# Turning the second product of every third unit around in a mixture-of-experts kernel

### Which function is being tuned?

```python
gates = softmax(xf @ Wg.T)                     # 4096 tokens, 8 experts
topw, topi = top_k(gates, 2)
C = int(round(2 * T * 1.05 / E))               # 1075 places for each expert
buf = zeros((E, C + 1, 256)).at[e_ord, pos].add(xf[tok_ord])[:, :C]
h = gelu(einsum('ecd,edh->ech', buf, W1) + b1, approximate=False)   # 256 -> 1024
y = einsum('ech,ehd->ecd', h, W2) + b2                              # 1024 -> 256
out = x + sum over the two choices of topw * y[expert, place]
```

### What does the change do?

In the third unit of seven experts (not of the eighth), `down_across` holds tiles of W2 still (128 x 128) and moves the unit's 308 hidden rows through them. That gives y with the features on the partitions, in two halves; ScalarE copies both to SBUF (`copy_across`), and six transpositions (`turn_back`) at the end of the step bring them back to rows, in banks that belonged to `ps_y[2]` and `ps_turn`. The bias, the scaling and the scatter-adds of these units all stand behind that. On GpSimd the three gathers of each step, in every unit, now stand together ahead of the step's three scatter-adds.

```diff
--- before.py
+++ after.py
@@ -92,6 +92,7 @@
         ps_xT, ps_score, ps_att, ps_place, ps_table = bank[0], (bank[1], bank[6]), bank[3:5], bank[5], bank[7]
         ps_pT, ps_count, ps_zeros = bank[2][:, 0:P], bank[2][:, P:2 * P], bank[2][:, 2 * P:4 * P]
         ps_up, ps_turn, ps_y = bank[0:3], bank[3:5], bank[5:8]
+        ps_back = (ps_y[2], ps_turn[1], ps_turn[0])
 
 
         ident = sb("ident", [P, P])
@@ -212,6 +213,7 @@
         h_f32 = sb("h_f32", [P, 3, UT * P])
         h_hi = [sb(f"h_hi{i}", [P, HC, UT * P], F32R) for i in range(2)]
         h_lo = [sb(f"h_lo{i}", [P, HC, UT * P], F32R) for i in range(2)]
+        yT = sb("yT", [P, KD, UT * P])
         y_sum = sb("y_sum", [P, UT, D])
         y_out = sb("y_out", [P, UT, D])
 
@@ -269,6 +271,7 @@
         unit_token_made, gate_copied = sem("unit_token_made"), sem("gate_copied")
         turned, in_hi_made, in_lo_made = sem("turned"), sem("in_hi_made"), sem("in_lo_made")
         up_made, gelu_made, h_hi_made, h_lo_made = sem("up_made"), sem("gelu_made"), sem("h_hi_made"), sem("h_lo_made")
+        yT_made, yT_copied = sem("yT_made"), sem("yT_copied")
         down_made, y_summed, y_ready, y_added = sem("down_made"), sem("y_summed"), sem("y_ready"), sem("y_added")
 
 
@@ -322,6 +325,10 @@
 
         def unit_cols(u):
             return (UT - 1) * P + tile_rows(u, UT - 1)
+
+        def is_across(u, last):
+
+            return u % UE == UE - 1 and not (last and u == BODY - 1)
 
         assert B == 4
         routed = []
@@ -527,9 +534,9 @@
                     pool.wait_ge(turned, unit + 1)
                     pool.wait_ge(gate_copied, unit + 1)
                     unit_tokens(it, u + 3)
+                    for j in range(UT):
+                        gather(it, u + 3, j)
                 for j in range(UT):
-                    if more:
-                        gather(it, u + 3, j)
                     n_rows, tile = token_rows(u, j), UT * unit + j
                     pool.wait_ge(y_ready, tile + UT + 1)
 
@@ -687,6 +694,11 @@
                     input_high(0, 1)
                 gelu(0, 0, c)
 
+            def copy_across(it, u, half):
+                e, N = 2 * it + u // UE, unit_cols(u)
+                act.wait_ge(yT_made, KD * e + half + 1)
+                act.copy(yT[:, half, 0:N], ps_y[half][:, 0:N]).then_inc(yT_copied, 1)
+
             def scale(it, u, j):
                 unit, m = BODY * it + u, tile_rows(u, j)
                 act.wait_ge(y_added, 16 * (UT * unit + j + 1))
@@ -705,6 +717,18 @@
                         gelu(it, u + 1, c)
                         if c == 5 and u + 2 < BODY:
                             input_high(it, u + 2)
+                    return
+                if is_across(u, last):
+                    for c in range(HC):
+                        gelu(it, u + 1, c)
+                        if c == 4:
+                            copy_across(it, u, 0)
+                        if c == 5:
+                            input_high(it, u + 2)
+                        if c == 6:
+                            copy_across(it, u, 1)
+                    for j in range(UT):
+                        scale(it, u, j)
                     return
                 for c in range(HC):
                     if not last or u + 1 < BODY:
@@ -1054,14 +1078,14 @@
                 dve.wait_ge(h_hi_made, HC * unit + c + 1)
                 dve.tensor_tensor(h_lo[u % 2][:, c, 0:N], h_f32[:, chunk % 3, 0:N], h_hi[u % 2][:, c, 0:N].bitcast(F32), ALU.subtract).then_inc(h_lo_made, 1)
 
-            def add_bias(it, u, j):
+            def add_bias(it, u, j, across=False):
                 unit, par, m = BODY * it + u, (u // UE) % 2, tile_rows(u, j)
                 tile = UT * unit + j
                 if u % UE == 0 and j == 0:
                     dve.wait_ge(b2_in[par], 16 * (it + 1))
                 dve.wait_ge(down_made, tile + 2)
                 dve.wait_ge(y_ready, tile + 1)
-                dve.tensor_tensor(y_sum[0:m, j], ps_y[j][0:m, 0:D], b2_wide[0:m, par], ALU.add).then_inc(y_summed, 1)
+                dve.tensor_tensor(y_sum[0:m, j], (ps_back if across else ps_y)[j][0:m, 0:D], b2_wide[0:m, par], ALU.add).then_inc(y_summed, 1)
 
             input_low(0, 0)
             for c in range(HC):
@@ -1082,6 +1106,7 @@
 
                     for j in range(UT):
                         add_bias(it, u, j)
+                late = is_across(u, last) or (last and BODY - 4 < u < BODY - 1)
                 for c in range(HC):
                     if more:
                         hidden_high(it, u + 1, c)
@@ -1092,16 +1117,19 @@
                             w1_low(e + 1, par, c // 2)
                         if u % UE == 1:
                             w2_low(e + 1, par, c // 2)
-                    if c == 2 and not (last and BODY - 4 < u < BODY - 1):
+                    if c == 2 and not late:
                         add_bias(it, u, 0)
-                    if c == 5 and not (last and BODY - 4 < u < BODY - 1):
+                    if c == 5 and not late:
                         add_bias(it, u, 1)
                     if c == 6 and (not last or u + 2 < BODY):
                         input_low(it, u + 2)
                 if more:
                     hidden_low(it, u + 1, HC - 1)
-                if not (last and BODY - 4 < u < BODY - 1):
+                if not late:
                     add_bias(it, u, 2)
+                if is_across(u, last):
+                    for j in range(UT):
+                        add_bias(it, u, j, True)
 
             steps_of_part3(dve, step3)
 
@@ -1289,6 +1317,8 @@
                 unit, ring = BODY * it + u, u % 3
                 pe.wait_ge(rows_in[ring], 16 * UT * (2 * it + u // 3 + (ring > 0)))
                 pe.wait_ge(in_lo_made, KD * unit)
+                if u % UE == UE - 1:
+                    pe.wait_ge(y_summed, UT * (unit - 1))
                 for k in range(KD):
                     for j in range(UT):
                         m = tile_rows(u, j)
@@ -1334,6 +1364,35 @@
                     if c == HC - 1:
                         ins.then_inc(down_made, 1)
 
+            def down_across(it, u, part):
+
+                unit, N, e, par = BODY * it + u, unit_cols(u), 2 * it + u // UE, (u // UE) % 2
+                for q in range(KD * part, KD * (part + 1) if part < HC - 2 else KD * HC):
+                    half, c = q // HC, q % HC
+                    to, cut = ps_y[half][:, 0:N], slice(half * P, (half + 1) * P)
+                    if c == 0:
+                        pe.wait_ge(y_summed, UT * unit + half + 1)
+                    if half == 0:
+                        pe.wait_ge(h_lo_made, HC * unit + c + 1)
+                    hi, lo = (h[u % 2][:, c, 0:N] for h in (h_hi, h_lo))
+                    pe.matmul(to, w2_hi[par][:, c, cut], hi, start=(c == 0), stop=False)
+                    pe.matmul(to, w2_lo[par][:, c, cut], hi, start=False, stop=False)
+                    ins = pe.matmul(to, w2_hi[par][:, c, cut], lo, start=False, stop=(c == HC - 1))
+                    if c == HC - 1:
+                        ins.then_inc(yT_made, 1)
+
+            def turn_back(it, u):
+
+                unit, e = BODY * it + u, 2 * it + u // UE
+                pe.wait_ge(yT_copied, KD * (e + 1))
+                pe.wait_ge(y_summed, UT * (unit + 1))
+                pe.wait_ge(in_lo_made, KD * (unit + 3))
+                for j in range(UT):
+                    m = tile_rows(u, j)
+                    for half in range(KD):
+                        ins = pe.transpose(ps_back[j][0:m, half * P:(half + 1) * P], yT[:, half, j * P:j * P + m], ident[:])
+                    ins.then_inc(down_made, 1)
+
             keep_warm(48)
             for j in range(UT):
                 pe.wait_ge(first_in[j], 16)
@@ -1358,6 +1417,16 @@
                         if c == HC // 2 and u + 2 < BODY:
                             turn(it, u + 2)
                     return
+                if is_across(u, last):
+
+                    for c in range(HC):
+                        up(it, u + 1, c)
+                        if c == HC // 2:
+                            turn(it, u + 2)
+                        if c < HC - 1:
+                            down_across(it, u, c)
+                    turn_back(it, u)
+                    return
                 for c in range(HC):
                     if not last or u + 1 < BODY:
                         up(it, u + 1, c)
```

### What does the profiler show before the change?

One profiled execution on the slowest core, in us unless ns is written; L12 is line 12 of the kernel. 1 busy time (PEld: TensorE's weight loads), 2 busy tenths in 40 slices (PEclk: granted clock), 3 DMA queues, 4 the chain that ended last, 5 costly groups with the idle time before them and its releaser, 6 DMA issues. The chain is left out here.

```text
span 541.7 us, 11283 instructions
## 1 busy us (share of the span) xinstructions
PE 507.6 (94%) x3575; PEld 480.0 (89%) x3577; DVE 315.8 (58%) x880; ACT 256.4 (47%) x629; POOL 267.8 (49%) x308
## 2 busy tenths in 40 slices
PE   6999875999999999999999999999999999999990
PEld 5877643599999999999999999999999999999990
DVE  6578867846655565556655555664666456653440
ACT  3789976234453454344444434453444435433230
POOL 8367644071454545446454564455455446553332
PEclk9999985599999999999999999999999999999997
DMA  7746333153534345324522542246243423222221
GB/s 214 242 146 210 104 132 120 40 147 116 122 71 101 59 118 120 52 45 120 134 43 34 136 118 44 44 126 136 38 86 82 125 40 50 51 41 27 31 27 18
DMA packets 41788, 50.27 MB, mean 93 GB/s; under 512 B 6167, under 2 KB 37495, under 8 KB 41743
## 3 DMA queue, kind: packets, MB, share of 16 engines
q0 software_dynamic: 14944, 18.05, 20.1%
q1 hardware_dynamic: 25439, 31.18, 18.0%
q10 hardware_dynamic: 1360, 0.53, 0.4%
HBM read 32.14 MB, written 17.59 MB: 92 GB/s over the span
## 5 line engine op out<-in xcount | busy, mean ns | idle before, releaser
L538 POOL DMA_INDIRECT out_dram<-y_out,unit_token x72 | 124.8, 1734 | 187.3 <-ACT y_out L695 91.7
L682 ACT ACTIVATE h_f<-bank,b1T 128x384 f32<-128x384 f32 (+1 forms) x192 | 105.7, 555 | 128.4 <-PE bank L1314 121.7
L1050 DVE CAST h_hi<-h_f 128x384 fp32r<-128x384 f32 (+1 forms) x192 | 69.7, 363 | 163.0 <-ACT h_f L682 160.4
L1331 PE MATMUL bank<-w_hi,h_hi 128*128 128x256 f32 (+1 forms) x576 | 164.4, 285 | 0.1
L1333 PE MATMUL bank<-w_hi,h_lo 128*128 128x256 f32 (+1 forms) x576 | 162.3, 282 | 0.0
L1332 PE MATMUL bank<-w_lo,h_hi 128*128 128x256 f32 (+1 forms) x576 | 162.2, 282 | 0.0
L1310 PE MATMUL bank<-in_hi,w_hi 128*128 128x384 f32 (+1 forms) x384 | 125.5, 327 | 0.1
L1314 PE MATMUL bank<-in_lo,w_hi 128*128 128x384 f32 (+1 forms) x384 | 125.3, 326 | 0.0
L1311 PE MATMUL bank<-in_hi,w_lo 128*128 128x384 f32 (+1 forms) x384 | 125.2, 326 | 0.0
L1332 PEld LDWEIGHTS bank<-w_lo,h_hi 128*128 128x128 f32 (+1 forms) x576 | 104.7, 182 | 0.7
L1331 PEld LDWEIGHTS bank<-w_hi,h_hi 128*128 128x128 f32 (+1 forms) x576 | 104.5, 181 | 0.8 <-DVE h_lo L1055 0.3
(11 more groups left out here) (164 smaller groups left out, 548.9 us busy)
## 6 DMA issues: line engine op xcount, KB each, us to landing
w_raw<-in_L_ffn_W_dram SPq DMA_DIRECT2D x16, 1024.0 KB, 6.3
rows_scratch<-rows SPq DMA_DIRECT2D x8, 528.0 KB
out_dram<-x SPq DMA_DIRECT2D x16, 256.0 KB
x_sb<-in_x_dram SPq DMA_DIRECT2D x15, 256.0 KB, 3.3
out_dram<-y_out,unit_token POOLq DMA_INDIRECT x72, 4.1
b_wide<-in_L_ffn_b_dram SPq DMA_DIRECT2D x8, 128.0 KB, 3.2
gathered<-rows_scratch,unit_token POOLq DMA_INDIRECT x63, 2.9
wq_sb<-in_L_xattn_Wq_dram ACTq DMA_DIRECT2D x1, 256.0 KB, 4.0
```

The source lines that it names most:

```text
L538: pool.indirect_dma_start(out[:, :], bass.IndirectOffsetOnAxis(ap=unit_token[0:n_rows, u, j:j + 1], axis=0), y_out[0:n_rows, j, :], None, ...
L682: act.activation(h_f32[:, chunk % 3, 0:N], ps_up[chunk % 3][:, 0:N], ACT.Gelu, bias=cols(b1T, HC * e + c, 1)).then_inc(gelu_made, 1)
L1050: dve.tensor_copy(h_hi[u % 2][:, c, 0:N], h_f32[:, chunk % 3, 0:N]).then_inc(h_hi_made, 1)
L1331: pe.matmul(to, hi, w2_hi[par][:, c, :], start=(c == 0), stop=False)
```

### What were the times without the change?

| what | value |
|---|---|
| time, median of 3 runs | 543.73 us (543.59 to 543.74) |
| the profiled execution: its own time, its span | 543.47 us, 541.7 us |
| TensorE busy, 130 to 500 us | all of it, granted clock 1.00 |
| TensorE busy, 520 to 541 us | 9.14 us of 21 |
| `down`, line 1331, matmuls with 256 columns | 576, and as many on 1332 and 1333 |
| starts of the last twelve scatter-adds, us | 477.80, 484.75, 489.92, 495.75, 500.40, 504.97, 510.07, 514.71, 520.01, 525.37, 530.00, 534.67 |
| scatter-add, from issue to landing, shortest, median, longest | 3.8, 4.1, 5.9 us |
| one gather on GpSimd, mean; scatter-add, mean | 1.11 us, 1.73 us |
| hidden_low, add_bias, gelu of 384 columns, mean | 0.55, 0.42, 0.56 us |

### Did it help?

The edit cost 1.8% of the run time.

The changed kernel takes 553.82 us (median of 4 runs, 553.38 to 554.53), the kernel before 543.74 us in the same session. The ratio is 1.0183, with a 95% interval of 1.0165 to 1.0200: the change costs 10 us. The profiled execution took 553.8 us, with a span of 552.1 us.

A forecast was written before the change was run, and what follows sets the result against it. TensorE bounds the third stage until about 529 us, then serial scatter-adds set the end. The tail eats the whole 8.1 us gain, and a microsecond or so of GpSimd lateness moves the chain back: 544.8 us, range 541.0 to 549.0.

The forecast's parts named there:

- the serial scatter-adds: At the kernel's end: scatter-adds, each waiting for the landing of the one before, set the end; last start at 534.7 us.
- 8.1 us in all: TensorE's gain over seven turned units, 1.15 us each: matmuls from 8.6 to 6.8 us, less the cost of turning back.
- the predicted 478.5: End in us of the last turned unit's step on TensorE, 8.1 us earlier than 486.6.
- 4.85 us between scatter-adds: Distance taken for the eleven scatter-adds that follow the first start near 481.3 us, putting the last at 534.7 us.
- 4.6 to 5.8: Distances in us claimed between the last twelve scatter-adds of the kernel before; 4.67 us when nothing disturbs them.
- GpSimd gets tight: Gathers at each step's head: GpSimd needs 50.7 us an expert against TensorE's 50.4; about a microsecond of lateness over six experts.
- 50.4 us for TensorE: TensorE's work for one expert in the changed kernel, set against GpSimd's 50.7 us.

### Why was the prediction wrong?

In what follows a turned unit is one whose second product is turned around, and "the twelve" are the last twelve scatter-adds; the last turned unit's three tiles are the first of them. The prediction was 544.8 us, with a range of 541.0 to 549.0; the kernel took 553.8 us. It had named the serial scatter-adds as what sets the end, which the runs bear out, and it put the first of the twelve at 481.3 us and the last at 534.7. They started at 489.63 and 544.90 us.

**The main cause of the 10 us.** A turned unit has all three tiles ready only after its step, where the old order scattered two of them during it, and TensorE's saving, which was to make up for that, didn't reach this point. In the last turned unit that starts the twelve at 489.63 us instead of 477.80. Each scatter-add waits for the one before it to land, so behind that start stands a chain of about 55 us (53.5 to 57.1 us in the ten kernels timed here). With the last turned unit alone turned and none of the six others, the kernel took 552.96 us against 543.6 of before, and GpSimd idled 8.59 us for the tile. A second delay stands beside it and is as long: with the six others turned and this one not, the tile was ready at about 478 us, but GpSimd, behind with its work, came to it at 487.97, and the kernel took 551.36 us. The two overlap and don't add.

**Missed: "8.1 us in all" of TensorE's gain.** This is the step that failed. The prediction added up seven times 1.15 us, noted that perhaps 0.3 us of each unit would be lost where the next `down` waits for the bias, left that out of its sum, and so put the end of the last turned unit's step at 478.5 us. The late tiles themselves were in its sum: without the 8.1 us its own first start would be 489.4 us, and 489.63 were measured. So the 8.3 us by which the first start was off are this gain, all but 0.2. Measured, that wait costs 0.92 us a unit (18.57 us from turn to turn on average, 17.65 with the wait gone), the turning back 0.84 us instead of 0.65, and the products give back 1.6 us (0.80 in the first half, the second taken to be the same) instead of 1.8. The sum is a little under zero: an expert takes TensorE 51.9 us, where it took 51.8, and in the last turned unit's step the turn stands at 478.33 us, where it stood at 478.39. With the first tile's bias added ahead of the last gelu's split, the wait vanished and the kernel took 546.74 us, 7.1 us less. The twelve began 7.4 us earlier, at 482.23 us: 5.8 us of that are TensorE's, which finished turning back at 480.71 us instead of 486.50, and 1.6 us are the tile's own bias, which no longer stands behind the split. (The 2.2 us that are then left to the predicted 478.5 fit the two sizes, 0.39 us a unit.) VectorE's durations had been at hand singly (0.56 for the gelu, 0.36 and 0.55 for the split, 0.42 for the bias), but the prediction didn't lay them end to end behind the last `up`.

**Mis-sized: 4.85 us between scatter-adds.** Over the twelve it was 5.02 us, which makes the other 1.9 us. (The prediction's "4.6 to 5.8" for the kernel before passes over the first distance there, 6.95 us, from 477.80 to 484.75.) Two distances stand out, 6.24 and 5.48 us. Most of that is ScalarE's third scale of the next unit, which waits for a landing with eight gelus behind it: TensorE stands 5.2 us, then runs at a granted clock of 0.51 for 5.8 us, the lower of its two levels, 1.2 GHz, and the next unit's tiles come late. With that scale moved back the two distances were 5.51 and 4.77 us and the mean 4.86, but the twelve began 0.6 us later, and the kernel took 552.56 us, 1.3 us less. The Trainium skill, TensorE: Matmul & The Clock Gate, What's actually happening, says that the clock is halved unless activity releases it; by that rule the trace agrees (1.00 before the stand, 0.51 behind it, 1.00 again from 511.3 us). It is a cost of 1.3 us here, not the cause.

**Right in size, but not where it was put: GpSimd gets tight.** The prediction had 50.7 us of GpSimd's work for an expert; 50.9 us were measured where no scatter-add waited for its tile. (Its 50.4 us for TensorE don't follow from the trace: 51.8 us less the 1.15 is 50.65.) It expected that to push the chain back by about a microsecond. In the changed kernel as it is TensorE needs 51.9 us, so GpSimd just keeps up and the tile's readiness decides. What the prediction didn't see is that a GpSimd without slack can't work off a delay once it has one: with only the first, third and fifth expert's unit turned, and TensorE's wait removed, the kernel still took 550.29 us, with a tile ready at 475.3 us and scattered at 486.16. With the gathers back between the scatter-adds wherever no unit is turned, that lag was gone, at 544.44 us; GpSimd then took 47.8 us for an unturned expert while it was late, where it had taken 51.6. Part of the lag, at most 4.7 us, went because TensorE itself came later in that run. Moved alone in the kernel before, the gathers cost nothing (544.06 us).

**Right: that the serial scatter-adds set the end.** Eleven us of standing and half clock on TensorE behind the start of the twelve were worth 1.3 us, and what moves their start moves the end. That chain exists because two scatter-adds may touch one row. The Trainium skill, DMA: Bandwidth & Descriptors, Rules for kernel authors, says that an accumulating DMA must wait for the semaphore of an earlier one on the same bytes. The kernels here all keep that wait, so no run shows what happens without it.

What stays open is whether TensorE's saving, 0.8 us a unit once the wait for the bias is gone (51.0 us for an expert, 51.8 before), can reach the end of the kernel. No run here was faster than the kernel before. Open too is how much of the lag with six units turned is the gathers' place: with the gathers back between the scatter-adds in that kernel TensorE stood 11.2 us for gathered rows, and the kernel took 558.91 us.

### What carries over to other kernels?

Where an engine works through a serial chain of waits that ends last, ask of a change first when it hands the chain its pieces, and only then how much work it saves. A saving on the busiest engine counts only after the dependent steps behind its last product have been laid end to end, in the order of the engine that runs them. And an order that "costs nothing" in itself may still use up the slack with which another change's delay would have been worked off; measure the two together and apart.

### What did the runs show of the hardware that was not expected?

- The start of a transposition of 128 x 128 in fp32 follows the one before it by 0.11 us, though each has a duration of 0.27 us in the trace. Six cost TensorE 0.57 us up to the next matmul where their input had long been there, and 0.63 us where they turn a result back (225.94 to 226.57 us). With 0.11 us ahead of them and 0.10 behind, the turning back costs 0.84 us.
- A scatter-add with no gather behind it landed hardly faster: a median of 3.9 us from issue to landing in the changed kernel, 4.1 us before. The undisturbed distance stayed 4.6 to 4.7 us.
- TensorE ran at full clock through the waits behind the turned units (0.7 us on average behind six of them, 1.9 us behind the last), with no stretch at half clock; behind the one wait of 5.2 us it fell to 0.51.
